# Four attention blocks on one core: key and value parts, row maxima and weight pieces moved within two narrow attentions

### What is the reference?

```python
x = x + _L2_xattn_ref(_layernorm(x), ctx_4096, ctx_4096, Wq, Wk, Wv, Wo)
x = x + _L2_ffn_ref(_layernorm(x), W_gate, b_gate, W_e, b_e)   # 8 experts, top 2

def _L2_xattn_ref(query, key, value, Wq, Wk, Wv, Wo):      # 32 heads, 8 key heads, HEAD_DIM 16
    q = (query @ Wq).reshape(b, sq, 32, 16).transpose(0, 2, 1, 3)
    k = (key @ Wk).reshape(b, sk, 8, 16).transpose(0, 2, 1, 3)
    v = (value @ Wv).reshape(b, sk, 8, 16).transpose(0, 2, 1, 3)
    k = jnp.repeat(k, 4, axis=1); v = jnp.repeat(v, 4, axis=1)
    scores = jnp.einsum('bhqd,bhkd->bhqk', q, k) * 16 ** (-0.5)
    probs = jax.nn.softmax(scores, axis=-1)
    out = jnp.einsum('bhqk,bhkd->bhqd', probs, v)
    return out.transpose(0, 2, 1, 3).reshape(b, sq, 512) @ Wo
```

### Which lines change?

In the narrow attentions the projections of keys and values move from steps 5 and 6 to steps 4 to 6 (not for the first two tiles). ScalarE takes the high half of the values, in block 2 also that of the keys, before the exponential of step 7 and not behind it. `max_hi` goes from ScalarE to VectorE, directly behind the last row maximum, and VectorE spreads three of the four rows of maxima where it spread two. In block 2 VectorE takes the remainders of keys and values ahead of the rows. The weights' pieces move to other steps, VectorE's part trails ScalarE's by two steps where it was one, and one weight (`w_ffn2` 1) is split in the feed-forward part of block 2 and no longer in its attention, for which the order of the weights changes.

```diff
--- before.py
+++ after.py
@@ -93,8 +93,9 @@
     a("w_ffn2", 0, 2048)
     a("w_ffn2", 1, 2048)
     o("w_ffn2", 7, 2048)
+    a("w_ffn2", 2, 2048)
     o("w_out3", 0, WOUT)
-    for e in range(2, 7):
+    for e in range(3, 7):
         a("w_ffn2", e, 2048)
     a("w_qkv3", 0, QKV)
     for g in range(1, G):
@@ -114,7 +115,8 @@
 SCORES_AT = {2: (0, 1), 3: (2, 3), 4: (4, 5), 5: (6,), 6: (7,)}
 FIRST_SCORES_AT = {2: (0, 1), 3: (2, 3), 4: (4, 5), 5: (6, 7)}
 PROJ_Q_AT = {0: (0,), 1: (1, 2, 3)}
-PROJ_KV_AT = {5: (0,), 6: (1, 2, 3)}
+PROJ_KV_AT = {4: (0,), 5: (1,), 6: (2, 3)}
+FIRST_KV_AT = {5: (0,), 6: (1, 2, 3)}
 OUT_PROJ_AT = {6: (0,), 7: (1, 2, 3)}
 
 
@@ -136,8 +138,8 @@
 def narrow_pieces(n, j):
 
     items = ((NUMBER["w_out0", 0], NUMBER["w_ffn0", 0]) if n == 0 else
-             (NUMBER["w_out2", 0], NUMBER["w_ffn2", 0], NUMBER["w_ffn2", 1]))
-    for k, at in zip(items, ((-3, -2, -1, 0), (23, 24, 31, 32)) if n == 0 else ((-3, -2, 0, 1), (22, 25, 26, 29), (47, 49, 59, 61))):
+             (NUMBER["w_out2", 0], NUMBER["w_ffn2", 0]))
+    for k, at in zip(items, ((-3, -2, 5, 6), (21, 22, 29, 30))):
         if j in at:
             return [(k, at.index(j))]
     return []
@@ -165,7 +167,9 @@
 
     e, b = ffn2_tile(r)
     if e == 0:
-        return [(NUMBER["w_ffn2", 7], b) if b < PIECES else (NUMBER["w_out3", 0], b - PIECES)]
+        return [(NUMBER["w_ffn2", 1], b) if b < PIECES else (NUMBER["w_ffn2", 7], b - PIECES)]
+    if e == 1 and b > PIECES or e == 2 and b == 0:
+        return [(NUMBER["w_out3", 0], (b - PIECES - 1) % PIECES if e == 1 else PIECES - 1)]
     if e < 6:
         return [(NUMBER["w_ffn2", e + 1], b - 1)] if 1 <= b <= PIECES else []
     return [(NUMBER["w_qkv3", 0], b - 1)] if e == 7 and 1 <= b <= PIECES else []
@@ -962,8 +966,9 @@
                             scores(f, e)
                     if g == (2 if b < B else 2) and b >= 1:
                         out_T(b - 1)
-                    if g in PROJ_KV_AT and p < B:
-                        proj_kv(p, PROJ_KV_AT[g])
+                    kv_at = PROJ_KV_AT if p > 1 else FIRST_KV_AT
+                    if g in kv_at and p < B:
+                        proj_kv(p, kv_at[g])
                     if g == 7 and f < B:
                         turn_max(f)
                     if g in OUT_PROJ_AT and 1 <= b < B:
@@ -1484,22 +1489,11 @@
                     act.activation(vn_hi[:, b % 4, :, 0:ND], bank[KV][:, P:2 * P].rearrange("p (g d) -> p g d", d=ND), ACT.Copy,
                                    scale=UNSCALE).then_inc(nb_vhi, 1)
 
-                def max_hi(b):
-                    BB = n * B + b
-                    act.wait_ge(ng_max, (BB + 1) * G)
-                    if BB:
-                        act.wait_ge(nb_maxT, BB)
-                        act.wait_ge(nb_max_lo, BB)
-                    src = negmax_n[:, :].rearrange("p (m c h) -> p m c h", m=2, c=4)
-                    act.activation(max_slots[:, 0], src, ACT.Copy, scale=1 / MAX_SCALE)
-                    act.activation(max_scaled[:, :], negmax_n[:, :], ACT.Copy, scale=1 / MAX_SCALE).then_inc(nb_max_hi, 1)
-
                 def spread_max(b):
                     act.wait_ge(nb_maxT, n * B + b + 1)
                     src = halves16(Q)[96:128, 0:512].rearrange("p (c t) -> p c t", c=4)
-                    for h in (2, 3):
-                        op = act.activation(max_rows(b)[:, h], src, ACT.Copy, scale=c("max_head")[96:128, h:h + 1])
-                    op.then_inc(nb_max_rows_act, 1)
+                    act.activation(max_rows(b)[:, 3], src, ACT.Copy,
+                                   scale=c("max_head")[96:128, 3:4]).then_inc(nb_max_rows_act, 1)
 
                 def soft(j):
                     J = n * UNITS + j
@@ -1551,15 +1545,16 @@
                                 ctx_high(t)
                     if not rope and g == 2 and p < B:
                         q_part(p)
+                    if g == 7 and p < B:
+                        v_part(p)
+                        if not rope:
+                            k_part(p)
                     if 0 <= j < UNITS:
                         soft(j)
+                    if rope and g == 7 and p < B:
+                        k_part(p)
                     if g == 7 and f < B:
                         spread_max(f)
-                    if g == 7 and p < B:
-                        v_part(p)
-                        k_part(p)
-                    if g == 6 and f < B:
-                        max_hi(f)
                     if g == (4 if b < B else 3) and b >= 1:
                         out_hi(b - 1)
                     if rope and g == 4 and p < B:
@@ -2025,19 +2020,27 @@
                 def row_max(b, g):
                     BB = n * B + b
                     dve.wait_ge(ng_scores, BB * G + g + 1)
-                    if g == 0 and BB:
-                        dve.wait_ge(nb_max_hi, BB)
                     ch, two = divmod(g, 2)
                     at = ch * HPG + 2 * two
                     dve.tensor_reduce(negmax_n[:, :].rearrange("p (m h) -> p h m", m=2)[:, at:at + 2, :],
                                       s_bank(b, g)[:, :].rearrange("p (i m t) -> p i m t", i=2, m=2), AXX, ALU.max,
                                       negate=True).then_inc(ng_max, 1)
 
+                def max_hi(b):
+                    BB = n * B + b
+                    dve.wait_ge(ng_max, (BB + 1) * G)
+                    if BB:
+                        dve.wait_ge(nb_maxT, BB)
+                        dve.wait_ge(nb_max_lo, BB)
+                    src = negmax_n[:, :].rearrange("p (m c h) -> p m c h", m=2, c=4)
+                    dve.tensor_scalar(max_slots[:, 0], src, 1 / MAX_SCALE, None, ALU.mult)
+                    dve.tensor_scalar(max_scaled[:, :], negmax_n[:, :], 1 / MAX_SCALE, None, ALU.mult).then_inc(nb_max_hi, 1)
+
                 def spread_max(b):
                     BB = n * B + b
                     dve.wait_ge(nb_maxT, BB + 1)
                     src = halves16(S0)[96:128, 0:512].rearrange("p (c t) -> p c t", c=4)
-                    for h in (0, 1):
+                    for h in (0, 1, 2):
                         op = dve.tensor_scalar(max_rows(b)[:, h], src, c("max_head")[96:128, h:h + 1], None, ALU.mult)
                     op.then_inc(nb_max_rows, 1)
 
@@ -2092,6 +2095,8 @@
                     if f < B:
                         for e in scores_at(f, g):
                             row_max(f, e)
+                            if e == G - 1:
+                                max_hi(f)
                     if n == 0 and b == -1:
                         if g == 1:
                             flow_roots(0, 3)
@@ -2106,9 +2111,11 @@
                         k_rope(p)
                     if g == 7 and 0 <= b < B:
                         normalise(b, 0)
+                    if not rope and g == 6 and p < B:
+                        kv_low(p)
                     if g == 6 and f < B:
                         spread_max(f)
-                    if g == 6 and p < B:
+                    if rope and g == 6 and p < B:
                         kv_low(p)
                     ln = 4 * n + 1
                     if b == B - 1:
@@ -2138,7 +2145,7 @@
                             hidden(0)
                     if g == 4 and b == B:
                         add(b - 1)
-                    for k, pc in narrow_pieces(n, j - 1):
+                    for k, pc in narrow_pieces(n, j - 2):
                         low(k, pc)
                 variances(ln, 3)
                 roots(ln, 3)
```

### What did one profiled run look like?

How to read it: one execution, slowest core, us unless ns; L and a number is a source line. 1 busy time by engine, 2 the same in 40 slices (tenths; PEclk the granted TensorE clock), 3 DMA queues, 4 the chain that set the end, 5 groups by cost and what they waited for, 6 DMA issues and landing times.

```text
span 2115.1 us, 39953 instructions
## 1 busy us (share of the span) xinstructions
PE 1965.8 (93%) x13904; PEld 1134.1 (54%) x13904; DVE 1583.5 (75%) x4075; ACT 1362.4 (64%) x3961; POOL 209.3 (10%) x217
## 2 busy tenths in 40 slices
PE   4888999999999999999975888999899999999779
PEld 2554444466666666666633555444555555555444
DVE  7777555777777777777777777767898898988873
ACT  5784112487777777777753784434788888888621
POOL 4871000000000000000000553000000000000020
PEclk8999999999999999999998998999999999999999
DMA  5420111144445444443440330211143333333301
GB/s 190 108 56 31 60 39 62 50 106 83 93 83 112 94 81 94 112 83 74 93 100 16 76 71 22 80 50 50 36 82 89 79 88 89 65 90 86 63 6 40
DMA packets 320233, 157.65 MB, mean 75 GB/s; under 512 B 309793, under 2 KB 309793, under 8 KB 312993
## 3 DMA queue, kind: packets, MB, share of 16 engines
q1 hardware_dynamic: 320032, 155.09, 31.0%
HBM read 77.44 MB, written 2.10 MB: 38 GB/s over the span
## 4 chain that ended last, share of the span: by engine, by line
PE 64%; DVE 21%; ACT 7%; issue 5%; POOL 2%; DMA 1%; ACTq 0%; SPq 0%; DVEq 0%; POOLq 0%
PE bank L762 60%; ACT hid L1741 3%; DVE hid L2350 2%; DVE masked L2309 2%; DVE wa_lo L1855 2%; DVE negmax L2313 1%; DVE x L2322 1%; DVE oT_lo L2340 1%; DVE negmax_n L2032 1%; POOL pT L698 1%; DVE stats L1878 1%; ACT probs L1700 1%; PE bank L860 1%; ACT bd_hi L1618 1%; DVE xnT_lo L1922 1%
## 5 line engine op out<-in xcount | busy, mean ns | idle before, releaser
L762 PE MATMUL bank<-xnT_hi,wa_hi 128*128 128x512 f16 x736 | 278.8, 379 | 4.7 <-PE bank L762 1.8
L762 PE MATMUL bank<-xnT_hi,wa_lo 128*128 128x512 f16 x736 | 278.8, 379 | 0.0
L762 PE MATMUL bank<-xnT_lo,wa_hi 128*128 128x512 f16 x736 | 278.8, 379 | 0.0
L762 PE MATMUL bank<-wo_hi,oT_hi 128*128 128x512 f16 x576 | 222.0, 385 | 29.4 <-DVE oT_lo L2340 28.1
L2350 DVE SCALAR_TENSOR_TENSOR hid<-probs,inv_total,hid 128x256 f16<-128x256 f32 (+1 forms) x512 | 180.0, 413 | 81.5 <-ACT hid L1741 81.5
L762 PE MATMUL bank<-wo_lo,oT_hi 128*128 128x512 f16 x576 | 222.0, 385 | 0.0
L762 PE MATMUL bank<-wo_hi,oT_lo 128*128 128x512 f16 x576 | 221.4, 384 | 0.0
L762 PE MATMUL bank<-wa_hi,xnT_hi 128*128 128x512 f16 (+3 forms) x640 | 203.2, 323 | 9.1 <-DVE wa_lo L1855 3.6
L762 PE MATMUL bank<-wa_lo,xnT_hi 128*128 128x512 f16 (+3 forms) x640 | 203.1, 323 | 0.0
L762 PE MATMUL bank<-wa_hi,xnT_lo 128*128 128x512 f16 (+3 forms) x640 | 202.9, 323 | 0.0
L1700 ACT ACTIVATE probs<-bank,negmax,rms_r 128x256 f32<-128x256 f32 x256 | 141.0, 560 | 95.1 <-DVE negmax L2306 95.1
(11 more groups left out here) (259 smaller groups left out, 4804.6 us busy)
## 6 DMA issues: line engine op xcount, KB each, us to landing
raw<-in_w_qkv_dram SPq DMA_DIRECT2D x18, 1536.0 KB, 6.8
raw<-in_w_out_dram SPq DMA_DIRECT2D x18, 1024.0 KB, 5.3
raw<-in_w_ffn_dram SPq DMA_DIRECT2D x15, 1024.0 KB, 5.0
pT<-hid SPq DMA_TRANSPOSE x256, 3.0
raw<-in_w_ffn0d_dram SPq DMA_DIRECT2D x7, 512.0 KB, 3.5
x<-in_x_dram SPq DMA_DIRECT2D x4, 512.0 KB, 10.8
expert_b<-in_ctxT_dram SPq DMA_DIRECT2D x4, 512.0 KB, 13.0
expert_b<-in_expert_b_dram SPq DMA_DIRECT2D x1, 2048.0 KB, 8.2
```

The lines of the kernel that those rows point to most:

```text
L762: mm = pe.matmul(dst, l, r, start=start and k == 0, stop=stop and k == n - 1)
```

### How fast was the old version?

| | before |
|---|---|
| median of 3 runs | 2119.94 us |
| lowest, highest | 2118.43, 2125.62 us |
| profiled execution: its own time, its span | 2116.93 us, 2115.1 us |
| TensorE matmul busy | 1965.8 us (93%) |
| VectorE busy | 1583.5 us (75%) |
| ScalarE busy | 1362.4 us (64%) |
| GpSimd busy | 209.3 us (10%) |
| mean granted clock of TensorE | 0.981 of full speed |

### What happened to the run time?

The edit saved 0.6% of the run time.

| | before | after |
|---|---|---|
| median, 16 runs each, taken together | 2123.52 us | 2109.35 us |
| lowest, highest | 2117.06, 2128.89 us | 2103.58, 2116.18 us |
| profiled execution: its own time, its span | 2116.93, 2115.1 us | 2109.68, 2107.9 us |
| mean granted clock of TensorE | 0.981 | 0.979 |

The ratio after to before is 0.994, with a 95% interval of 0.9929 to 0.995: about 12.7 us less. Executions of one kernel differ mostly with the granted clock of TensorE: the changed kernel took 2103.58 us at a mean of 0.983 and 2116.18 us at 0.974.

A forecast was written before the change was run, and what follows sets the result against it. In the narrow attentions TensorE was taken as nearly full, losing time to waits on row maxima and at the tile boundary. Pieces 4.5 us plus boundaries 4.5 us made 9 us: 2119.9 - 9 = 2111 us, range 2104 to 2118 us.

The forecast's parts named there:

- First step: Narrow attentions of blocks 2 and 0: moving weight pieces' remainders away from row maxima, and four pieces out, saves 4.5 us.
- term of 1.2 us for block 0: Block 0's attention with its eight pieces: about half of block 2's 2.4 us comes back, 1.2 us.
- term of 0.9 us for the four pieces that leave: Block 2's attention: four pieces leaving for a feed-forward part that TensorE bounds save another 0.9 us.
- Second step: Tile boundaries: maxima scaled sooner, next tile's first exponential follows sooner; 0.3 us a tile, over 15 tiles 4.5 us.
- danger: Tile boundary: the key halves push back the last exponential, helping add a wait of about 0.5 us per boundary.
- The rival: Boundaries: VectorE's later third row and key halves add about 0.5 us each, giving 2123 us; no chance of its own.

### Why was the prediction near in its sum and wrong in its places?

A narrow attention runs eight tiles of eight steps, both counted from 0; the time of a step is the distance between two transposed scores of TensorE, and the boundary is the last step of a tile.

**The sum.** Forecast were 9 us less than 2119.9 us, 2111 us; measured were 12.7 us less (ratio 0.994, 0.9929 to 0.995) and a median of 2109.35 us. That the total came within 2 us is in part luck: the forecast started from the median of three executions, 2119.9 us, and that of sixteen is 2123.5 us, while the gain was larger than forecast, and its terms missed both ways. The main cause is that TensorE waits less in block 2's attention, which became 10.3 us shorter (121.08 to 110.80 us): 5.2 us in step 2, where the plain scores waited for keys that were turned too late, 3.5 where they waited for row maxima behind weight pieces, and 1.6 in the rest of one tile. Taking the change apart shows that no single part owns the gain. With the pieces' steps and the maxima's scaling and rows changed, and the key part left as it was (the projections of keys and values, ScalarE's halves and VectorE's remainders of them), the kernel took 0.9923 (0.9897 to 0.9949) of the time before, no less gain than with all three parts. Each part alone gave gain too: pieces 0.9965, maxima 0.9952, keys 0.9948. What they have in common is a chain in each tile that ends in TensorE: ScalarE's key halves, VectorE's remainder of them, the transfer that turns the keys, and the first plain score of step 2, with the row maxima behind it.

**First step: the pieces cost by standing between row maxima.** Right in mechanism; its size came out in block 2 and not in block 0. The forecast took 2.4 us back in block 2's tile with four pieces, 1.2 us in block 0 and 0.9 us for four pieces that leave the attention. In the full change steps 3 to 6 of that tile fell by 3.5 us (9.67 to 6.18); with the pieces alone moved they fell by 3.3 us and the whole tile by 2.7 us (18.36 to 15.67), as its step 2 rose. Block 0's two tiles with pieces fell by 2.95 us (33.07 to 30.12) in the full change, but by only 0.4 us with the pieces alone; the maxima alone took 2.2 us off them and the keys alone 2.25 us. So the term of 1.2 us for block 0 was too large by about 0.8 us, and what was won there came from the other parts. How a piece costs is seen in the timelines of VectorE and TensorE before (start, duration, and in brackets the idle time ahead with what ended it; L1855 is a piece's remainder, L2032 a row maximum):

```profile
1223.31 1.41 DVE L1855 SCALAR_TENSOR_TENSOR wa_lo<-raw,wa_hi 128x512 f16<-128x512 f32 x1
...
1225.31 1.27 DVE L2032 TENSOR_REDUCE negmax_n<-bank 128x4 f32<-128x512 f32 x2
1226.50 0.89 DVE L1855 SCALAR_TENSOR_TENSOR wa_lo<-raw,wa_hi 128x512 f16<-128x512 f32 x1
...
1226.04 0.39 PE L860 MATMUL bank<-bd_lo,bd_hi 128*128 128x256 f16 x2 [1.96 <-DVE negmax_n L2032]
...
1228.05 0.61 PE L860 MATMUL bank<-bd_lo,bd_hi 128*128 128x256 f16 x2 [0.81 <-DVE negmax_n L2032]
```

Two remainders stand between the maxima, and the plain scores, which need a bank freed by the maximum, wait 1.96 and 0.81 us. With the pieces moved, VectorE's timeline has the four maxima in one run:

```profile
1225.07 2.53 DVE L2025 TENSOR_REDUCE negmax_n<-bank 128x4 f32<-128x512 f32 x4
```

The term of 0.9 us for the four pieces that leave stays open: with these alone moved out of the attention, the kernel took 0.9995 (0.9983 to 1.0007), which shows no gain and doesn't exclude 0.9 us.

**Second step: 0.3 us a tile at the boundary, because the maxima are scaled sooner and the next tile's first exponential follows sooner.** This step failed in its place. The boundaries of block 2's tiles 1 to 5 took 14.51 us before and 14.92 us after. The ordinary tiles of block 2 did get shorter, by 0.55 to 0.68 us, twice the 0.3 us forecast, but in step 2, where the plain scores of the next tile wait for its keys to be turned by a transfer. Before, that transfer left at the start of step 1, 2.45 us ahead of the step that needs it; after, in the last step of the tile before, 5.02 us ahead, and step 2 fell from about 2.0 to 1.39 us. That it is the keys is shown by a kernel in which only the order of ScalarE's and VectorE's key and value work in block 2 was changed: step 2 was 1.39 us in tiles 1 to 5, and the time 0.9966 (0.995 to 0.9981) of before. Moving the maxima alone also shortened step 2 (14.31 to 11.38 us over six tiles), since ScalarE then reaches the key halves sooner and the transfer leaves 3.02 us ahead in tiles 2 to 5.

So maxima and keys take away the same wait, and this is a part of why the gains don't add up: in block 2's attention pieces, maxima and keys alone took off 2.8, 5.7 and 8.1 us, 16.7 in all, and together 10.3. The measured times differ by more, 28.6 us in sum against 12.7 together, but they hold differences of the granted clock too. As an estimate, with all executions shifted to one granted clock (0.979) by the 1.35 us per 0.001 that executions of the same kernel differ by, the parts alone gain 2.7, 7.1 and 6.2 us, 16 in all, and the full change about 10 us.

The forecast listed key halves ahead of the last exponential only as a danger. It called TensorE nearly full there, which was busy 103 of 121 us, and named only the waits on maxima and rows; 2.2 us in five waits marked "issue" and 1.9 us in one wait on the transfer stood in the same list. The trace named the wait in tile 6, before, as the timelines of the transfer queue and TensorE show:

```profile
1266.40 1.23 SPq L580 DMA_TRANSPOSE bd_lo<-squares  x1
...
1267.39 0.39 PE L882 MATMUL bank<-bd_hi,bd_lo 128*128 128x512 f16 x1 [0.99 <-ACT pT L1514]
1269.64 0.58 PE L860 MATMUL bank<-bd_lo,bd_hi 128*128 128x256 f16 x2 [1.86 <-DMA bd_lo<-squares]
```

The transfer left only 0.99 us ahead of step 2 here, and the plain score ran 3.2 us behind it. In the ordinary tiles the plain score ran 3.2 us behind the transfer too (1236.52 to 1239.75 us in tile 4), but the wait read only "issue", and as one of 0.40 us was easily passed over.

**The rival: every boundary gains about 0.5 us, and the time is 2123 us.** The longer boundary came in block 0 alone, and not by VectorE's third row. Block 0's six boundaries (tiles 0 to 5) rose from 18.75 to 21.36 us, 0.43 us each, in the full change; with the key part alone they took 20.99 us, with the maxima alone 17.88 us, with pieces and maxima but the old key part 18.29 us. The loss of time that the rival drew from it did not come, since the tiles grew by less than their boundaries. The timelines of TensorE and ScalarE in block 0 after (L766 here is the product with the values, L874 turns the maxima, L886 is the next tile's first transposed score; ScalarE's L1478 is the keys' work, L1495 its row of maxima):

```profile
95.08 0.18 PE L766 MATMUL bank<-v_hi,pT 128*128 128x17 f16 x1 [0.39 <-POOL pT L702]
...
95.39 0.61 PE L874 MATMUL bank<-ident,max_parts 128*128 128x128 f16 x8
97.97 0.38 PE L886 MATMUL bank<-bd_hi,bd_lo 128*128 128x512 f16 x1
...
96.61 0.56 ACT L1478 ACTIVATE squares<-kn 128x128 f16<-128x128 f32 x2
97.19 0.68 ACT L1495 ACTIVATE bd_hi<-bank,const 32x512 f16<-32x512 f16 x1
```

and the same boundary with the key part taken back out of the changed kernel (its lines of TensorE are L765, L873 and L885, ScalarE's row is L1493):

```profile
92.38 0.18 PE L765 MATMUL bank<-v_hi,pT 128*128 128x17 f16 x1
...
92.69 0.61 PE L873 MATMUL bank<-ident,max_parts 128*128 128x128 f16 x8
95.08 0.38 PE L885 MATMUL bank<-bd_hi,bd_lo 128*128 128x512 f16 x1
...
93.92 0.68 ACT L1493 ACTIVATE bd_hi<-bank,const 32x512 f16<-32x512 f16 x1
94.62 0.28 ACT L1487 ACTIVATE v_hi<-bank 128x128 f16<-128x128 f32 x1
```

With the key part ScalarE makes the key halves ahead of its row of maxima, which ends at 97.87 us, just ahead of the score at 97.97 us; without it the row ends at 94.60 us, 0.48 us ahead. From the turning of the maxima to the score that is 2.58 against 2.39 us, or 0.19 us of the 0.64 us by which this boundary is longer (3.66 against 3.02 us). The other 0.45 us lie ahead of the turning, where TensorE waits 0.39 us for GpSimd's remainder; it reached this step sooner, as its step 6 took 2.10 us and not 2.42 us. In block 2 the key part wins 3.6 us in step 2 over six tiles. In block 0 it adds 3.1 us to six boundaries, but only 0.9 us to tiles 1 to 5 as a whole (75.70 us without it, 76.61 us with it). A kernel with the key order in block 2 and the old one in block 0, beside the other two parts, was not tried.

**What stays open.** The total of block 0's attention differs by up to 3.4 us between traces of kernels whose block 0 is the same (121.27 and 124.63 us), in tiles 0, 4, 6 and 7, so its total is not read more finely than that; the sums over single steps above come from tiles that repeat, and that over its two tiles with pieces (3 and 4) is good to about 0.6 us. The pieces' 7.4 us are more than the 2.7 us of that one tile and the 2.8 us of the whole attention; at one granted clock the estimate above is 2.7 us. Whether a kernel itself raises the granted clock, and so owns a part of what the shift takes out, was not separated.

The Trainium skill, in "DMA: Bandwidth & Descriptors", section "Rules for kernel authors", advises to issue a transfer early and to wait for it late. This trace agrees: 2.45 us of lead left a wait, 5.02 us left none. The Trainium skill's "Perfetto Trace Analysis", section "DMA Instruction — HWDGE (DVE, Sync)", says that the profiled window of such a transfer leaves out the movement of the data; here too the row of the transfer ends at 1237.80 us, and the score that reads it starts at 1239.75 us.

### What carries over to other kernels?

When a pipelined tile has a step that is longer than its matmuls, follow the step's first waiting instruction back to where its transfer was issued; a short wait marked only "issue" in an ordinary tile may be the named transfer wait of a barer tile. Parts of a change that shorten the same chain do not add up, so measure each part alone and the whole without each, and hold executions of the same granted clock against each other. The same reordering can help one stage and hurt its sister: split it by stage before judging it.

### What did the runs show of the hardware?

A stretch with waits can cost more than the waits, when the granted clock falls. In block 2's tile 6 before, TensorE waited for the keys, and its granted clock then fell to half, 1.2 GHz of 2.4, for the next 4 us (per stretch its length, busy us of TensorE, its weight loads, VectorE, ScalarE and GpSimd, then the granted clock as a share of full speed, the share of DMA and its GB/s):

```profile
1263.80:1267.00 3.20, 2.60 (x34) 1.41 (x31) 1.71 (x8) 3.13 (x8) 1.15 (x1) 1.00 0.00 0
1267.00:1270.00 3.00, 0.75 (x3) 0.38 (x4) 2.67 (x5) 2.81 (x6) 2.58 (x2) 0.76 0.46 87
1270.00:1274.00 4.00, 4.00 (x40) 2.94 (x38) 3.21 (x5) 1.20 (x3) 1.79 (x3) 0.50 0.01 2
```

After, with step 2 of that tile down from 4.23 to 2.20 us, the clock stayed whole in the same part of the tile:

```profile
1264.00:1268.00 4.00, 3.41 (x54) 2.50 (x53) 3.25 (x7) 3.29 (x8) 3.63 (x4) 1.00 0.02 6
```

The other steps of tile 6 went from 11.29 to 9.65 us. But the wait for the keys does not decide this by itself. With only the order of key and value work in block 2 changed, that wait was gone (step 2 took 2.55 us), and the clock still stood near half in the two steps behind it:

```profile
1271.34:1272.90 1.56, 1.56 (x20) 1.02 (x17) 1.56 (x2) 0.93 (x2) 1.21 (x2) 0.51 0.02 5
1272.90:1274.85 1.95, 1.72 (x19) 0.89 (x17) 1.85 (x4) 1.44 (x4) 1.27 (x2) 0.52 0.03 8
```

With the key part taken back out of the changed kernel the wait was there (step 2 took 3.47 us), and the clock stayed whole, in step 2 and behind it:

```profile
1257.50:1260.97 3.47, 1.56 (x22) 1.25 (x22) 2.29 (x6) 1.91 (x4) 3.38 (x3) 1.00 0.41 78
1260.97:1261.92 0.95, 0.95 (x19) 0.79 (x17) 0.85 (x2) 0.54 (x2) 0.00 (x0) 1.00 0.00 0
```

There the other steps took 9.66 us. In the kernel with only the key order changed they took 11.07 us, and with the whole key part alone 10.82 us, though the clock stayed whole. So the 1.6 us belong to no single part, and what made the clock fall in one trace and not in another is open.

Tile 3 of block 2, where the scores waited for maxima behind pieces, had a granted clock of 0.91 before and TensorE was busy 15.18 us; after, it was busy 13.82 us at 1.00. As an estimate from these two busy times, 1.4 us of what was won there is the clock.
